# Two-layer gated cross-attention with experts and a lookup-table MLP: the joints between its phases reordered, and the first products of joined weights computed in the first phase

## What was changed

Five places are changed. (1) In phase A the 18 `keep_warm` matmuls give way to the four products of joined weights of group 0; their weights are loaded in two parts into free space of `work`, and ACT and DVE copy the products to `joined` in SBUF. The loads at the start are reordered, and some work of the first phase on DVE, ACT and POOL stands later. (2) In the merged stage ACT and DVE take the joins of group 0 from `joined`; several pieces of A and B change places; the first load of `sp_B` is now that of group 1. (3) The first query product of C is issued ahead of the wait for the last addition of B. (4) From C to D, the gate-up products of steps 3, 4 and 5 and the third hidden step stand earlier, the addition of C's first half stands ahead of most of the choices, and upper and lower halves of D have four buffers and not three. (5) The last additions wait for one tile each, and each tile is stored by its own transfer. Left out below: new semaphores and constants, index forms of the four buffers, one moved step of POOL in phase A, and ACT's counterparts of moves that are shown for PE or DVE.

```diff
@@ buffers of the first phase
         wS_in_raw, sel_raw = work[:, 0:NWS], work[0:E + 1, NWS:NWS + NSEL]
+        joined = work[:, 7800 - 4 * 512:7800].rearrange("p (r n) -> p r n", r=4)
+        wC0 = work[:, 7800 - 4 * 512 - GCW:7800 - 4 * 512]
         sq4 = sq.rearrange("p (t k n) -> p t k n", t=TILES, k=2)
@@ products of joined weights
+        def wC(w):
+            return (w[:, 0:HG * D].rearrange("p (h n) -> p h n", h=HG),
+                    w[:, HG * D:NQK].rearrange("p (h n) -> p h n", h=HG // 2),
+                    w[:, NQK:HG * D + HG * DV].rearrange("p (h n) -> p h n", h=HG // 2),
+                    w[:, HG * D + HG * DV:GCW].rearrange("p (h n) -> p h n", h=HG))
+
+        def join_products(w, bank, r):
+            wqT, wkT, wvT, wo1 = wC(w)
+            for i in range(2):
+                h = 2 * (r % 2) + i
+                for c in range(DC) if r < 2 else ():
+                    last = nc.tensor.matmul(ps[:, bank, i * D + c * DV:i * D + (c + 1) * DV],
+                                            wqT[:, h, c * P:(c + 1) * P], wkT[:, h // 2, :], start=True, stop=True)
+                if r >= 2:
+                    last = nc.tensor.matmul(ps[:, bank, i * D:(i + 1) * D], wvT[:, h // 2, :],
+                                            wo1[:, h, :], start=True, stop=True)
+            last.then_inc(*Bp["join_done"].up())
+
+        def pe_A_joins(pe):
+            pe.wait_ge(wC0_qk_in, 16)
+            join_products(wC0, 0, 0)
+            join_products(wC0, 1, 1)
+            pe.wait_ge(wC0_vo_in, 16)
+            join_products(wC0, 2, 2)
+            join_products(wC0, 3, 3)
+
         def pe_A_start(pe):
@@ pe_A_start
-            keep_warm(18, 0)
+            pe_A_joins(pe)
             pe_A_turn(pe, 0)
             front_pe(pe, 1, OUT_A)
+            pe.wait_ge(joined_act, 2)
+            pe.wait_ge(joined_dve, 2)
             pe_A_scores(pe, 0)
             pe.wait_ge(ident_A_ready, 3)
-            pe.wait_ge(wA_lo_ready, 2)
-            pe.wait_ge(bias_lo_ready, 2)
@@ act_A_start
             act_A_v(act, 0)
-            act.wait_ge(wS_in, 16)
-            nc.scalar.copy(wS_hi, wS_in_raw).then_inc(setup_act, 1)
+            for r in (1, 2):
+                act.wait_ge(*Bp["join_done"].at(0, r + 1))
+                nc.scalar.copy(joined[:, r], ps[:, r, :]).then_inc(joined_act, 1)
             act_A_qk(act, 0)
             front_upper(act, 1, OUT_A)
...
             act_A_prep(act, 0)
+            act.wait_ge(wS_in, 16)
+            nc.scalar.copy(wS_hi, wS_in_raw).then_inc(setup_act, 1)
@@ dve_A_start, dve_A
             dve_A_var(dve, 0, (1, 0))
-            dve.wait_ge(lut_in, 16)
-            lp = lut.rearrange("p (j b) -> p j b", b=2)
-            nc.vector.tensor_tensor(lut_step, lp[:, :, 1], lp[:, :, 0], ALU.subtract).then_inc(setup_dve, 1)
+            dve.wait_ge(*Bp["join_done"].at(0, 1))
+            nc.vector.tensor_copy(joined[:, 0], ps[:, 0, :]).then_inc(joined_dve, 1)
             dve_A_scale(dve, 0)
+            dve.wait_ge(*Bp["join_done"].at(0, 4))
+            nc.vector.tensor_copy(joined[:, 3], ps[:, 3, :]).then_inc(joined_dve, 1)
+            dve_A_k(dve, 0)
+            front_lower(dve, 1, OUT_A)
+            dve_A_ctx(dve, 1)
             dve.wait_ge(wA_hi_ready, 2)
             r = slice(NWC + 2 * D, NWA)
             nc.vector.tensor_tensor(wA_lo[:, r], stage[:, r], wA_hi[:, r].bitcast(F32),
                                     ALU.subtract).then_inc(wA_lo_ready, 1)
-            dve_A_k(dve, 0)
-            front_lower(dve, 1, OUT_A)
-            dve.wait_ge(x_in, 16)
-            front_stats(dve, 2, 2)
-            dve_A_ctx(dve, 1)
         def dve_A(dve, g, more):
...
             dve_A_top(dve, g, 1)
+            if g == 0:
+                dve.wait_ge(x_in, 16)
+                front_stats(dve, 2, 2)
+                dve.wait_ge(lut_in, 16)
+                lp = lut.rearrange("p (j b) -> p j b", b=2)
+                nc.vector.tensor_tensor(lut_step, lp[:, :, 1], lp[:, :, 0], ALU.subtract).then_inc(setup_dve, 1)
             if g:
@@ pe_B_join
             if r == 0:
-                pe.wait_ge(B_prep_in, g * 16 + 16)
+                pe.wait_ge(B_prep_in, g * 16)
             pe.wait_ge(*Bp["join_lo"].at(g, r))
-            for i in range(2):
-                h = 2 * (r % 2) + i
-                for c in range(DC) if r < 2 else ():
-                    last = nc.tensor.matmul(ps[:, 0, i * D + c * DV:i * D + (c + 1) * DV],
-                                            wqT[:, h, c * P:(c + 1) * P], wkT[:, h // 2, :], start=True, stop=True)
-                if r >= 2:
-                    last = nc.tensor.matmul(ps[:, 0, i * D:(i + 1) * D], wvT[:, h // 2, :],
-                                            wo1[:, h, :], start=True, stop=True)
-            last.then_inc(*Bp["join_done"].up())
+            join_products(stage, 0, r)
@@ pe_AB
             pe.wait_ge(*Bp["dve"].at(g, 1))
+            pe_A_probs(pe, a, 0)
             pe_B_gate_up(pe, g, 2)
-            pe_A_probs(pe, a, 0)
             pe_A_probs(pe, a, 1)
@@ pe_AB
                 pe_B_gate_up(pe, g, k)
-                if k == 5:
-                    pe.wait_ge(*Bp["h2"].at(g, 5))
-                pe_B_join(pe, g, k - 5)
+                pe_B_spread(pe, g, k - 2)
                 pe_B_down(pe, g, k - 4)
-                pe_B_spread(pe, g, k - 2)
             pe_B_gate_up(pe, g, EC)
-            pe.wait_ge(*Bp["join_lo"].at(g, 3))
+            pe.wait_ge(*Bp["h2"].at(g, 5))
             front_pe(pe, 5, 0)
             for k in range(EC - 4, EC - 1):
+                pe_B_spread(pe, g, k + 2)
                 pe_B_down(pe, g, k)
-                pe_B_spread(pe, g, k + 2)
-            pe.wait_ge(*front["lo_ready"].at(5, 1))
-            pe_B_join(pe, g, 3)
             pe_B_down(pe, g, EC - 1)
@@ act_B_join
+        def join_of(g, r):
+            return (ps[:, 0, :] if g else joined[:, r]).rearrange("p (h n) -> p h n", h=2)
+
         def act_B_join(act, g, r):
-            act.wait_ge(*Bp["join_done"].at(g, r + 1))
+            if g:
+                act.wait_ge(*Bp["join_done"].at(g, r + 1))
+            elif r == 0:
+                act.wait_ge(*A["x_done"].at(GROUPS, 0))
+                act.wait_ge(joined_dve, 2)
             w = JOIN[r][0][:, bass.ds(g * HG + 2 * (r % 2), 2), :]
-            nc.scalar.copy(w, ps[:, 0, :].rearrange("p (h n) -> p h n", h=2)).then_inc(*Bp["join_hi"].up())
+            nc.scalar.copy(w, join_of(g, r)).then_inc(*Bp["join_hi"].up())
@@ dve_AB
         def dve_AB(dve):
             a, g = GROUPS - 1, 0
             dve_A_top(dve, a, 0)
+            dve_A_top(dve, a, 1)
             dve_B_logits(dve, g)
-            dve_A_top(dve, a, 1)
             dve_A_lower(dve, a - 1)
@@ dve_AB
             dve_B_gated(dve, g, 4)
+            dve_A_add(dve, a)
             front_norm(dve, 5, 1)
-            dve_A_add(dve, a)
             for k in range(5, EC):
                 dve_B_weighted(dve, g, k - 3)
...
             dve_B_gated(dve, g, EC)
+            dve_B_weighted(dve, g, EC - 2)
             front_lower(dve, 5, 0)
-            dve_B_weighted(dve, g, EC - 2)
             dve_B_weighted(dve, g, EC - 1)
@@ pe_C_start
             x_split(pe, 8)
-            for n in range(PAIRS1):
+            pe_C_query(pe, 0, 0)
+            pe.wait_ge(*Bp["x_done"].at(GROUPS, 0))
+            for n in range(1, PAIRS1):
                 pe_C_query(pe, 0, n)
@@ dve_C
             choose(0, (2,))
-            take_bits(1, (0,))
+            take_bits(1, (0,) if more else every)
             lower_z(0, 0)
@@ dve_C
             sums(1, 1)
-            take_bits(1, (1, 2, 3))
+            if more:
+                take_bits(1, (1, 2, 3))
+            else:
+                choose(1, (0,))
             lower_probs(1)
             front_lower(dve, 9 + g, 3)
-            choose(1, (0, 1, 2))
+            if not more:
+                add(0)
+            choose(1, (0, 1, 2) if more else (1, 2))
             take_bits(2, (0,))
             for k in range(BG):
                 lower_z(1, k)
-            add(0)
+            if more:
+                add(0)
             take_bits(2, (1, 2, 3))
@@ dve_C
             choose(2, (0, 1, 2))
+            if not more:
+                dve_D_hidden(dve, 0, 2)
             add(1)
             dve.wait_ge(*C["x_done"].at(g, 2))
-        def pool_C(pool, g):
+        def pool_C(pool, g, more):
@@ pool_C
             level1(2, (0,))
+            if not more:
+                pool_D_lower(pool, 0, 0)
+                pool_D_lower(pool, 0, 1)
             lower(2)
@@ pe_D_down, pe_D
             for t in range(TILES):
-                last = mm3(ps[:, 6 + t, 0:D], fh_hi[k % 3][0:n, t * P:(t + 1) * P],
-                           fh_lo[k % 3][0:n, t * P:(t + 1) * P], fd_hi[0:n, k, :], fd_lo[0:n, k, :],
+                last = mm3(ps[:, 6 + t, 0:D], fh_hi[slot_D(g, k)][0:n, t * P:(t + 1) * P],
```

(106 more changed lines are left out.)

1 line of the change is left out of this document (added).

## The program it belongs to

```python
# x 16x64x256, ctx_1024 16x64x128, all float32
x = x + tanh(g_xattn[0]) * _L0_xattn_ref(_layernorm(x), ctx, ...)   # phase A: 16 heads of 16
x = x + tanh(g_ffn[0])   * _L0_ffn_ref(_layernorm(x), ...)          # phase B: 16 experts, top 4, and a shared one
x = x + tanh(g_xattn[1]) * _L1_xattn_ref(_layernorm(x), ctx, mask)  # phase C: 16 heads of 128, 8 key heads
x = x + tanh(g_ffn[1])   * _L1_ffn_ref(_layernorm(x), ...)          # phase D
return x

# phase B
comb = sum(one_hot(selected_experts) * routing_weights)     # top 4 of 16, weights sum to 1
for e in range(16):
    mixed = mixed + comb[:, e:e+1] * (silu(flat @ Wg[e]) * (flat @ Wu[e]) @ Wd[e])
out = mixed + shared * sigmoid(flat @ shared_gate_w)

# phase C
scores = (text @ Wq) @ (vision @ Wk).T / scale              # per head
out = softmax(masked scores) @ (vision @ Wv) @ Wo

# phase D: each weight is lut[idx], 16 values, 256 to 688 and back
h = silu(x @ lut[gate_idx].T) * (x @ lut[up_idx].T)
out = h @ lut[down_idx].T
```

## Baseline

| | |
|---|---|
| time, median of 3 runs | 417.21 us (415.37 to 418.82) |
| time of the profiled execution | 418.69 us |
| its span | 416.6 us |
| PE matmul busy | 383.1 us (92%) |
| DVE busy | 311.0 us (75%) |
| ACT busy | 192.9 us (46%) |
| POOL busy | 168.3 us (40%) |
| moved by DMA | 16.31 MB, mean 39 GB/s |
| mean granted PE clock | 0.988 |

### Profiler output for the unedited kernel

One profiled execution on the slowest core, in us unless ns is written; L12 is line 12 of the kernel. 1 busy time (PEld: TensorE's weight loads), 2 busy tenths in 40 slices (PEclk: granted clock), 3 DMA queues, 4 the chain that ended last, 5 costly groups with the idle time before them and its releaser, 6 DMA issues. The chain is left out here.

```text
span 416.6 us, 8991 instructions
## 1 busy us (share of the span) xinstructions
PE 383.1 (92%) x3604; PEld 359.1 (86%) x3612; DVE 311.0 (75%) x707; ACT 192.9 (46%) x399; POOL 168.3 (40%) x208
## 2 busy tenths in 40 slices
PE   1999989898999999899899999999999998699995
PEld 1777878787899999799899898999989997699995
DVE  4888888496668586775488988899899789746642
ACT  3658567443424333244255725554652565133331
POOL 4155843332222312213165345447534654233432
PEclk9999999789999999999999999999999999899999
DMA  6502202300030120300200020020001000000000
GB/s 213 207 2 77 78 4 77 127 2 3 0 127 0 41 87 2 128 0 2 67 13 2 2 67 1 2 66 1 2 2 53 3 2 0 2 0 27 28 25 25
DMA packets 6956, 16.31 MB, mean 39 GB/s; under 512 B 1138, under 2 KB 4723, under 8 KB 6404
## 3 DMA queue, kind: packets, MB, share of 16 engines
q1 hardware_dynamic: 6916, 15.75, 11.2%
HBM read 14.70 MB, written 1.05 MB: 38 GB/s over the span
## 5 line engine op out<-in xcount | busy, mean ns | idle before, releaser
L1669 POOL TENSOR_SCALAR work<-work,lut_step,lut 128x344 f32<-128x344 int32 (+1 forms) x60 | 42.3, 717 | 55.3 <-DVE work L1596 53.6
L309 PE MATMUL ps<-wB_hi,workr 128*128 128x256 f32 x224 | 52.3, 296 | 6.8 <-POOL workr L1824 4.4
L309 PE MATMUL ps<-xT_hi,wB_hi 128*128 128x256 f32 x176 | 52.0, 296 | 1.9 <-DVE x L601 1.1
L309 PE MATMUL ps<-xT_lo,wB_hi 128*128 128x256 f32 x176 | 50.4, 286 | 0.0
L309 PE MATMUL ps<-xT_hi,wB_lo 128*128 128x256 f32 x176 | 50.3, 286 | 0.0
L1262 POOL TENSOR_TENSOR workr<-work,workr 128x256 fp32r<-128x256 f32 (+1 forms) x36 | 22.9, 637 | 67.5 <-ACT workr L1071 67.5
L309 PE MATMUL ps<-wN_hi,shared_r 128*128 128x256 f32 x256 | 47.7, 281 | 1.3 <-DVE x L1583 1.3
L309 PEld LDWEIGHTS ps<-wB_hi,workr 128*128 128x128 f32 x224 | 38.9, 191 | 9.3 <-POOL wB_lo L1674 3.6
L1611 DVE COPY_PREDICATED work<-work 128x1376 f32<-128x1376 int32 (+5 forms) x36 | 41.3, 1147 | 2.3
L309 PEld LDWEIGHTS ps<-wN_hi,shared_r 128*128 128x128 f32 x256 | 40.2, 188 | 1.5 <-DVE shared_r L1573 1.5
L309 PE MATMUL ps<-xT_hi,wM_hi 128*128 128x256 f32 x128 | 36.7, 287 | 3.6 <-ACT work L1437 2.2
(11 more groups left out here) (208 smaller groups left out, 1089.2 us busy)
## 6 DMA issues: line engine op xcount, KB each, us to landing
stage<-in_wC SPq DMA_DIRECT2D x4, 1280.0 KB, 5.6
stage<-in_wB SPq DMA_DIRECT2D x4, 768.0 KB, 4.3
stage<-in_idx SPq DMA_DIRECT2D x4, 536.0 KB, 3.4
stage<-in_wA SPq DMA_DIRECT2D x2, 512.0 KB, 5.2
out<-x SPq DMA_DIRECT2D x4, 256.0 KB, 2.1
x<-in_x SPq DMA_DIRECT2D x2, 256.0 KB, 4.9
x<-in_x SPq DMA_DIRECT2D x1, 512.0 KB, 6.4
ctx_n<-in_ctx_n SPq DMA_DIRECT2D x4, 128.0 KB, 2.1
```

Source lines behind the costliest of these rows:

```text
L309: last = nc.tensor.matmul(out, l, r, start=start and i == 0, stop=stop and i == 2)
L1669: nc.gpsimd.tensor_scalar(lev[:, j, 0:n], bits[:, 0, 0:n], lut_step[:, j:j + 1], lut[:, 2 * j:2 * j + 1], ALU.mult, ALU.add).then_inc(*C[" ...
```

## Forecast, written ahead of the run

TensorE, busy 383.1 of 416.6 us, was taken as the bound: only its work, idle time and clock move the end. Terms 3.2 + 1.1 + 1.5 - 0.8 + 1.3 + 2.6 + 0.8 + 1.2 = 10.9 gave 406.3 us, range 402 to 412.

## Timing with the edit

Change in run time: -2.7%.

| | before | after |
|---|---|---|
| time, median of 4 runs | 418.01 us (415.37 to 419.57) | 406.77 us (405.18 to 408.39) |
| span of the profiled execution (its time) | 416.6 us (418.69) | 406.3 us (408.39) |
| PE busy | 383.1 us | 378.1 us |
| granted clock of that execution | 0.988 | 0.996 |

The ratio is 0.9734, with a 95% interval of 0.9701 to 0.9768: faster, by 11.2 us of medians.

A forecast was written before the change was run, and what follows sets the result against it.

The forecast's parts named there:

- Products out of the merged stage: Merged stage: the first group's four joined products leave TensorE's queue, gaining 3.2 us, and cost nothing where they replace 18 matmuls.
- GpSimd's exposed lower halves: Merged stage: less TensorE work exposes waits for GpSimd's lower halves, giving 0.8 us back.
- The feared late loads: Start: extra 1.3 MB of early loads arrives late, TensorE idles and falls to half speed; some 8 us lost there.
- The load's wait: Merged stage: the second group's load starts earlier, which closes the wait for it, gaining 1.1 us.
- From C to D: Joint from C to D: waits of 1.3 and most of 3.4 us close, about 2 us comes back, net 2.6.
- Reordered merged stage: Merged stage: reordered maxima, probabilities and addition close short waits, gaining about 1.5 us.
- The clock: Behind the C to D wait: a half-speed stretch costs 1.5 us, of which half, 0.8 us, is counted as gained.
- From B to C and the end: One query product under B's addition gains 1.3 us; hidden addition, shorter wait and smaller store at the end gain 1.2.

## Review

### Why the prediction was right in the total and wrong in its terms

406.3 us was forecast as the likeliest case, and the median was 406.77. The direction and the sum held. Of the terms, that for a load's wait was wrong, that for the merged stage's order came by another way, those for the clock and for the joint from C to D were mis-sized in opposite directions, and that the total met the forecast so closely is luck.

**The main cause.** TensorE limits this kernel (378 of 406 us busy), and the change took work and waits out of its queue at the joints. The largest share is the four products of group 0. They moved from the merged stage, where TensorE had no time to spare, to a place in the first phase where it had only been kept busy by 18 matmuls that nobody reads. With these products back in the merged stage the kernel took 411.4 us, 4.8 us more by the ratio to the kernel before, and the stretch around them took 38.57 us and not 35.52. With 13 unread matmuls in their place and the products left in the first phase, that stretch took 38.06 us and the kernel 410.0 us: most of the products' cost is the mere time of TensorE. By the ratios the products cost 4.8 us, with 2.7 of uncertainty, and the unread matmuls 2.8, with 2.5; in the traces the stretch around them is longer by 3.05 and 2.5 us. The other 6 us came in three parts of about 2 us each: with the old order of the joint from C to D back the kernel took 408.9 us, with that of the merged stage 409.5 us, with that of the joint from B to C and of the end 409.5 us. Each of these three is smaller than its uncertainty (about 2.4 us); what the traces place for them is 2.45, 1.2 and 2.4 us. These three rest on one trace each.

**Products out of the merged stage: right.** Forecast were 3.2 us for the products and 0.8 us back for GpSimd's exposed lower halves. With the products back, the stretch around them took 3.05 us more. The waits for GpSimd's lower halves there were 0.9 us, and 0.4 with the products back, so 0.5 us came back; TensorE's waits between 72 and 113 us were in all 4.7 us, and 5.2 with the products. The products took TensorE 3.7 us in the first phase, where the filler had taken 4.28. They cost nothing there, as forecast: with full clock the merged stage began at 75.7 to 76.2 us with them in the first phase, and at 76.05 with the filler in their place. The feared late loads did not come: the transfers ran at 371 GB/s from 12 to 20 us (198 before), and TensorE worked 7.87 of those 8 us in both kernels. The first phase of the profiled execution began slower all the same: its group was turned at 23.42 us and not at 22.64. Most of that is one run of twelve matmuls at the start:

```profile
12.91 3.48 PE L309 MATMUL ps<-shared_r,workAr 128*128 128x512 f32 x12
...
13.12 4.10 PE L312 MATMUL ps<-shared_r,workAr 128*128 128x512 f32 x12
```

The first line is the kernel before, the second the kernel after. In the kernel after five of the twelve start 0.43 to 0.56 us behind the one before them, in the kernel before two do (0.41 and 0.56), and the others 0.23 to 0.26 us. It is not the loads: with only the joint from B to C and the end undone, and the same early loads (358 GB/s from 12 to 20 us), the twelve took 3.04 us. 512 columns in 0.43 us are 1.2 a nanosecond, which fits the lower clock, though the windows of the profile have 1.00 there.

**The load's wait: the step that failed.** The 1.1 us wait for a load in the profile before was taken for the second group's, which the change starts earlier. In the trace it stands at 176.8 us, ahead of the products of the fourth group, and nothing in the change touches that load. After the change the wait is still there (0.93 us in the profiled execution, 0.8 to 1.2 us in the others without the products in the merged stage), and in some executions a second one ahead of the third group's products (0.85 us in the profiled one). So nothing of the 1.1 us was gained. The list of waits gives a line and a writer, and all groups share both; the start time in the timeline would have told them apart.

**From C to D: the right mechanism, the loss in another place.** Forecast were 2.6 us of closed waits after about 2 us back, and 0.8 us of clock, 3.4 us in all; 2.0 us were measured and 2.45 placed. The waits of 1.3 and 3.4 us closed and the half clock behind them went, so that the joint was 3.75 us shorter than with the old order. The 2 us back were expected because the next group's rows are turned before their normalisation is ready: that wait was 0.25 us. Two other costs stood in its place. One was a new wait of 1.15 us for GpSimd: its scaling of probabilities took 2.55 us and not 1.04, because a predicated copy of VectorE ran beside it. With that copy moved, two scalings took 2.05 us and not 3.56 and the wait was gone, but the wait for the decoded weights grew from 0.4 to 2.1 us, and the time (407.5 us) could not be told from 406.8. The other was about 1 us later on: GpSimd computes the inverse root of the next group one step later in every group of D. VectorE idled 2.71 us for it, and TensorE went from turn to turn in 13.94 and 14.23 us and not in 13.56; that the one causes the other is read from the traces, no run moved that step alone. Both could have been seen ahead: the trace of the kernel before has four scalings of 2.5 to 2.6 us beside such copies, and the diff tells which work now stands beside which, and what an order that helps the first group does to the others through shared code.

**Reordered merged stage: the right size by the wrong mechanism.** 1.5 us of short waits were to close; 2.0 us were measured and 1.2 placed. Waits of 0.9 and 0.8 us closed and one shrank from 1.1 to 0.3, but one of 1.3 us appeared and one grew from 0.8 to 1.6: TensorE waited 4.7 us between 72 and 113 us, and 5.1 with the old order. The gain came through the clock as far as the traces show it: it was 0.77 and 0.81 in the windows at 80 and 84 us in both traces with the old order (1.7 us lost) and 1.00 in all six with the new. Why it held is open.

**The clock: mis-sized.** 0.8 us were counted, for the half-speed stretch behind the C to D wait alone: half of 1.5 us, where the row of clock 0.57 over 4 us gives (1 − 0.57)·4 = 1.7. The stretch went whole, with 1.7 us lost when the old order was put back. The merged stage had such stretches too (clock 0.66, 0.77 and 0.81 in the three windows of 4 us from 76 us on, 3.0 us lost). Over the whole kernel the lost clock fell from about 5.1 us (mean 0.988 in 14 runs) to 1.0 us (mean 0.9975 in 4 runs), so up to 4.1 of the 11.2 us came through the clock. That is an upper bound, and it is contained in the parts above, not added to them.

**From B to C and the end: right.** 1.3 + 1.2 us were forecast, 2.0 measured and 1.1 + 1.3 placed: with the old order the waits of 1.1 us ahead of C's first query and of 1.0 us ahead of the last down product were back.

So the total was met closely because errors of both signs met. Between the two profiled executions, the merged stage with the rest of B's first group gained 6.1 us where 3.9 were forecast: clock was gained there that nobody had counted, 3.0 us of it lost before. The way from there to C gained 1.2 us where 2.4 were forecast, as the load's wait stayed. From the last mask product of C to the end it was 3.9 where 4.6 were forecast.

### What to carry to other kernels

Filler that only keeps TensorE busy is a place for real work: whatever of a later, full stage depends on inputs alone can replace it, and is worth its full TensorE time where it is taken away. When a wait is priced, read from the timeline which round of the loop it belongs to, and when code shared by all rounds is reordered for the sake of the first, look what it does to the others. Where the granted clock is below 1.00 in a stretch, count that loss beside the waits: a new order can win it back with the waits as long as before.

### What the runs showed of the hardware

- GpSimd and VectorE slow each other. A `tensor_tensor` of GpSimd on 128x512 took 2.51 to 2.56 us, and not 1.04 to 1.08, each of the five times that it began while a predicated copy of VectorE (1.89 us for 128x1376) ran. At the joint from C to D the copy was not longer for it (3.54 us with the two that follow, 3.58 for the three in the kernel before). The Trainium skill, page "SBUF — State Buffer", section "SBUF: two separate sides", describes the pair of ports that VectorE and GpSimd share as an exclusive lock, held for a whole instruction while the other one blocks. The trace agrees as far as the order goes: the copy ended at 335.75 us, and the scaling that began at 334.06 ended at 336.62. VectorE was slowed as well in the next round, where GpSimd began first: three such copies took 4.72 us with two of GpSimd's lower halves beside them (3.19 us for these two), and 3.97 to 3.99 us in the two kernels with the old order there.

```profile
347.62 3.19 POOL L1887 TENSOR_TENSOR workr<-work,workr 128x256 fp32r<-128x256 f32 x2 [0.77 <-ACT workr L1834]
...
347.80 4.72 DVE L1649 COPY_PREDICATED work<-work 128x1536 f32<-128x1536 int32 x3
```

- TensorE went to half clock in places where it had been busy most of the time and had waited no longer than 0.9 us (3.11 of 4 us busy in the window at 80 us, with the clock at 0.77), not only behind a long wait. It also did so to a different extent from run to run: the mean clock of the kernel before was 0.982 to 0.994 in 14 runs, which is 5 us of clock between the extremes, and the profiled execution of the kernel after was at 0.50 in one stretch in which all the other kernels' had 1.00:

```profile
60.00:63.00 3.00, 3.00 (x68) 2.09 (x69) 2.44 (x4) 0.37 (x1) 3.00 (x2) 0.50 0.04 8
```

What decides it was not settled. A change worth 2 us can't be told from single runs here.
